# Three PSUM banks for the maximum pass; transposed row maxima in the banks of the score products

**Trace summary.** How to read it: one execution, slowest core, us unless ns; L and a number is a source line. 1 busy time by engine, 2 the same in 40 slices (tenths; PEclk the granted TensorE clock), 3 DMA queues, 4 the chain that set the end, 5 groups by cost and what they waited for, 6 DMA issues and landing times.

```text
span 587.1 us, 10179 instructions
## 1 busy us (share of the span) xinstructions
PE 503.0 (86%) x2770; PEld 309.8 (53%) x2770; DVE 378.7 (65%) x1104; ACT 305.5 (52%) x754; POOL 250.8 (43%) x426
## 2 busy tenths in 40 slices
PE   2999689699999999999798699999988999279990
PEld 1556344334645545545445353543427889279990
DVE  7351598468778778788577569978812767125563
ACT  2723246535846737648535553674845665136650
POOL 7342055246346354354253225477310334764451
PEclk9975599899999999999999799999977999779996
DMA  5069917997626608518606421656412000153123
GB/s 169 18 162 281 316 31 180 161 108 165 133 49 145 142 21 203 110 44 188 140 20 161 100 56 29 145 154 263 113 42 75 21 26 30 52 149 104 34 71 119
DMA packets 55095, 66.47 MB, mean 113 GB/s; under 512 B 20768, under 2 KB 39200, under 8 KB 54912
## 3 DMA queue, kind: packets, MB, share of 16 engines
q1 hardware_dynamic: 52032, 60.54, 43.6%
q0 software_dynamic: 2496, 5.13, 2.6%
q10 hardware_dynamic: 512, 0.13, 0.1%
HBM read 23.04 MB, written 16.95 MB: 68 GB/s over the span
## 4 chain that ended last, share of the span: by engine, by line
PE 59%; DVE 12%; DMA 11%; issue 8%; ACT 4%; POOL 4%; SPq 3%; ACTq 0%; DVEq 0%; POOLq 0%
PE bank L1392 11%; PE bank L1427 10%; PE bank L1413 8%; PE bank L1624 5%; DMA stack<-mrow 4%; PE bank L1320 4%; DVE m L1004 4%; POOL slot_x L640 3%; DVE bank L1009 3%; PE bank L1616 2%; PE bank L1324 2%; PE bank L1603 1%; DMA slot_x<-xe,slot_i 1%; DMA stack<-content 1%; PE bank L1436 1%
## 5 line engine op out<-in xcount | busy, mean ns | idle before, releaser
L783 ACT ACTIVATE probs<-bank 128x512 f32<-128x512 f32 (+3 forms) x384 | 171.4, 492 | 141.9 <-PE bank L1413 139.3
L1392 PE MATMUL bank<-stack 120*128 120x512 f32 (+2 forms) x384 | 151.6, 404 | 16.5 <-DVE m L1009 8.4
L1413 PE MATMUL bank<-stack 121*128 121x512 f32 (+2 forms) x384 | 150.7, 421 | 10.2 <-DMA stack<-mrow 7.5
L672 POOL TENSOR_SCALAR_AFFINE_SELECT probs<-probs 128x128 f32<-128x128 f32 x256 | 73.1, 298 | 140.7 <-ACT probs L783 138.3
L1392 PEld LDWEIGHTS bank<-stack 120*128 120x128 f32 x384 | 74.5, 195 | 98.6 <-DVE m L1009 42.4
L1004 DVE TENSOR_REDUCE m<-bank 128x1 f32<-128x512 f32 x128 | 88.1, 688 | 19.6 <-PE bank L1392 18.9
L1413 PEld LDWEIGHTS bank<-stack 121*128 121x128 f32 x384 | 71.1, 192 | 54.6 <-ACT probs L783 29.7
L1009 DVE CUSTOM_DVE_ANT_0 bank<-bank,mask 128x128 f32<-128x128 f32 (+3 forms) x128 | 62.3, 506 | 34.5 <-PE bank L1392 33.9
L1009 DVE CUSTOM_DVE_ANT_0 bank<-bank,mask,m 128x128 f32<-128x128 f32 (+3 forms) x128 | 71.1, 555 | 15.5 <-PE bank L1392 7.2
L1427 PE MATMUL bank<-probs,vals 128*9 128x512 f32 (+3 forms) x768 | 80.6, 500 | 0.1
L1242 DVE TENSOR_TENSOR hid<-bank,sg 128x352 f32<-128x352 f32 x46 | 24.1, 524 | 31.0 <-ACT sg L895 21.1
(11 more groups left out here) (170 smaller groups left out, 728.3 us busy)
## 6 DMA issues: line engine op xcount, KB each, us to landing
stack<-rot_kh SPq DMA_DIRECT2D x64, 128.0 KB, 2.4
stack<-rot_qh SPq DMA_DIRECT2D x64, 128.0 KB, 2.4
stack<-content SPq DMA_DIRECT2D x16, 384.0 KB
stack<-rot_kl SPq DMA_DIRECT2D x32, 128.0 KB, 2.4
content<-probs SPq DMA_DIRECT2D x8, 512.0 KB, 5.4
stack<-rot_ql SPq DMA_DIRECT2D x32, 128.0 KB, 2.6
slot_x<-mask SPq DMA_DIRECT2D x2, 1472.0 KB, 16.6
gu_in<-gate_up SPq DMA_DIRECT2D x8, 352.0 KB, 5.9
```

The lines of the kernel that those rows point to most:

```text
L672: pool.affine_select(out=tri_p, in_=tri_p, compare_op=ALU.is_ge, fill=0.0, base=0, pattern=[[1, P]], channel_multiplier=-1).then_inc(maske ...
L783: act.activation(probs[c][:, j, p_off(c, kt):p_off(c, kt) + width], ST[(before(c, j) + kt) % len(ST)][:, at:at + width], ACT.Exp, scale=SC ...
L1392: pe.matmul(MX[n % len(MX)][:, 0:width], qs[p][0:QK, j, q0:q0 + P], ks[p][0:QK, j, k0:k0 + width], start=True, stop=True).then_inc(mx_done, 1)
L1413: pe.matmul(ST[n % len(ST)][:, 0:width], ks[p][0:QK + 1, j, P * kt:P * kt + P], qs[p][0:QK + 1, j, q0:q0 + width], start=True, stop=True). ...
```

**Old kernel.**

| | before |
|---|---|
| median of 3 runs | 591.43 us (591.23 to 593.39) |
| the profiled execution | 588.82 us, span 587.1 us |
| TensorE matmul busy | 503.0 us, 86% |
| VectorE busy | 378.7 us, 65% |
| ScalarE busy | 305.5 us, 52% |
| GpSimd busy | 250.8 us, 43% |

**Computes.**

```python
q = jnp.concatenate([q_content, q_rope], axis=-1)      # 8 + 32 wide per head
k = jnp.concatenate([k_content, k_rope], axis=-1)
scores = jnp.einsum('bhqd,bhkd->bhqk', q, k) * scale
scores = jnp.where(causal[None, None], scores, -jnp.inf)
attn = jax.nn.softmax(scores, axis=-1)
out = jnp.einsum('bhqk,bhkd->bhqd', attn, v)
```

**Modification.** The maximum pass gets a third bank. The bank that held only the transposed maxima is now one of the three of the score products, and each transposition takes one turn in their rotation. `score_banks` walks through TensorE's program order, gives each score product and each transposition the next of the three banks, and notes the use three before it, whose reader (an exponential, or the copy to `mrow`) must be done. The early wait for `conl` goes from 5 to 6, since the second transposition now lands in another bank of the stage before.

```diff
--- before.py
+++ after.py
@@ -79,6 +79,22 @@
     return nxt, n, turned, nxt and n >= 2
 
+def score_banks(banks):
+
+    order = [(0, 1, m) for m in range((LEAD - 2) // KT)]
+    for u in range(UNITS):
+        for s in range(ITEMS):
+            for k in range(SLOTS):
+                order += [(u, 0, before(s // HG, s % HG) + kt) for kt in SCORES[s // HG][k]]
+                _, _, m, nxt = plan(s, k)
+                if m is not None and not (nxt and u == UNITS - 1):
+                    order.append((u + nxt, 1, m))
+    place = {use: i % banks for i, use in enumerate(order)}
+    older = {use: order[i - banks] if i >= banks else None for i, use in enumerate(order)}
+    return place, older
 
 PRODUCTS = {(q // 2, 3 * (q % 2)): q for q in range(8)}
@@ -228,8 +244,9 @@
         token = part(2 * TB).rearrange("p (k t o) -> p k t o", k=2, o=1)
 
         bank = [ctx.enter_context(nc.psum_tensor(f"bank{i}", [P, CH], F32)) for i in range(8)]
-        MX, ST = bank[0:2], bank[2:5]
-        PV, MT, WK = bank[5], bank[6], bank[7]
+        MX, ST = (bank[0], bank[1], bank[4]), (bank[6], bank[2], bank[3])
+        PV, WK = bank[5], bank[7]
+        place, older = score_banks(len(ST))
 
         GB, UB, XB, YB, HB = bank[0:2], bank[2:4], bank[4], bank[5], bank[6]
 
@@ -381,6 +398,22 @@
         def pv_before(u):
             return QUADS * u - 2 * KT if u > 0 else 0
 
+        def score_bank(u, n):
+            return ST[place[u, 0, n]]
+
+        def turn_bank(u, m):
+            return ST[place[u, 1, m]]
+
+        def wait_older(eng, use):
+
+            if older[use] is None:
+                return
+            u, turned, n = older[use]
+            if turned:
+                eng.wait_ge(mrow_ok, 8 * u + n + 1)
+            else:
+                eng.wait_ge(exp_done, PER_UNIT * u + n + 1)
+
         @block.sync
         def _(sp):
 
@@ -760,7 +793,7 @@
                 act.wait_ge(mt_done, 8 * v + m + 1)
 
                 wait(act, ld_m[(m - 2) % HG], 32 * v + 16 * (m // HG) + (16 if m % HG >= 2 else 0))
-                act.activation(mrow[:, m % 2, :], MT[0:KT, 0:P], ACT.Copy, scale=-1.0).then_inc(mrow_ok, 1)
+                act.activation(mrow[:, m % 2, :], turn_bank(v, m)[0:KT, 0:P], ACT.Copy, scale=-1.0).then_inc(mrow_ok, 1)
 
             def max_row(v, m):
 
@@ -781,7 +814,7 @@
                     act.wait_ge(pv_done, (pv_before(u) - KT if c == 0 else pv_before(u)) + kt + 1)
 
                 act.activation(probs[c][:, j, p_off(c, kt):p_off(c, kt) + width],
-                               ST[(before(c, j) + kt) % len(ST)][:, at:at + width], ACT.Exp,
+                               score_bank(u, before(c, j) + kt)[:, at:at + width], ACT.Exp,
                                scale=SCALE).then_inc(exp_done, 1)
 
             def pv_copy(v, c):
@@ -1396,8 +1429,8 @@
                 c, j = m // HG, m % HG
                 wait(pe, mx_read, PER_UNIT * u + before(c, j) + WORK[c])
 
-                wait(pe, mrow_ok, 8 * u + m)
-                pe.transpose(MT[0:KT, 0:P], m4[:, j, :], ident[:, :]).then_inc(mt_done, 1)
+                wait_older(pe, (u, 1, m))
+                pe.transpose(turn_bank(u, m)[0:KT, 0:P], m4[:, j, :], ident[:, :]).then_inc(mt_done, 1)
 
             def score(u, c, j, kt):
 
@@ -1408,9 +1441,9 @@
                 if kt == 0:
                     pe.wait_ge(ld_m[j], 32 * u + 16 * (c + 1))
 
-                wait(pe, exp_done, PER_UNIT * u + n + 1 - len(ST))
+                wait_older(pe, (u, 0, n))
                 q0 = CH * c + CH - width
-                pe.matmul(ST[n % len(ST)][:, 0:width], ks[p][0:QK + 1, j, P * kt:P * kt + P],
+                pe.matmul(score_bank(u, n)[:, 0:width], ks[p][0:QK + 1, j, P * kt:P * kt + P],
                           qs[p][0:QK + 1, j, q0:q0 + width], start=True, stop=True).then_inc(st_done, 1)
 
             def quad(u, c, kt):
@@ -1491,7 +1524,7 @@
                 if n >= KT + 1 and (n - 1) % KT == 0:
                     if n == KT + 1:
 
-                        pe.wait_ge(conl, 5)
+                        pe.wait_ge(conl, 6)
                     turn_max(0, n // KT - 1)
```

**Forecast.** The prediction took TensorE, nearly filled in the attention units, as the bound, so only its real stops at the maximum pass could be gained: 591.4 - 5 - 2 + 3 = 587.4 us. It predicted 587.5 us, range 579 to 596.

**After the run.** Change in run time: +0.83%.

The changed kernel took 597.2 us (median of 20 runs, 592.92 to 604.92), the kernel before 591.43 us in its 20 runs beside them (588.72 to 596.77). The ratio is 1.0083, with a 95% interval of 1.0056 to 1.011: slower by 0.8%, some 5 us. The ratio leaves disturbed runs of both kernels out, so it is not the quotient of the medians. The forecast was 587.5 us, and faster; the time lies outside the range of 579 to 596.

What follows compares the result with a forecast made beforehand.

Steps and rivals of the forecast that it cites:

- TensorE is nearly filled in the attention units: Between 100 and 460 us TensorE is busy 59.73 and 59.57 of two 60 us stretches; only its real stops can be gained.
- The third maximum bank brings 7 us: Maximum pass, waits for VectorE: about 5 us of the 8.0 us open idle time removed, plus about 2 us of hidden waits.
- The turn in the score banks gives back 3 us: Scores behind a transposition have one bank less; half of 64 transposes at 0.1 us open each lose about 3 us.
- The strongest way to the other side: Score products wait for ScalarE's in-order copy: 64 turns at 0.2 us against 7 us less, about 597 us; chance of slower 0.24.

**Why the forecast of a faster kernel was wrong.**

The cause of the measured outcome: the transposed maxima, 4 x 128 numbers, now sit in a score bank until ScalarE, which works in order and has the exponentials of the slot in front of it, copies them out. TensorE, which is also in order, then stops at the score product that wants this bank. With nothing moved but this copy, to the head of the slot, the changed kernel went from 1.0083 to 0.9913 of the kernel before, and its steady unit from 43.0 to 41.41 us. A second, smaller part comes from the same sharing: the transposition now needs a score bank itself and stops until an exponential has left it, 1.1 us in a steady unit, which the early copy does not remove.

A steady unit here is one of the three attention units at the full clock, from 156 to 279 us in the kernel before, 41.0 us each. In it the sharing alone (two maximum banks, the eighth bank unused) cost 2.6 us, of which 1.4 went when the copy was moved (43.64 to 42.25 us) and all but 0.3 when a fourth bank joined the rotation (41.29 us). The third maximum bank gave back 0.6 us (43.64 to 43.0 us, the unit of the changed kernel). The three steady units of the changed kernel took 6.6 us more than those before (2.0, 2.8 and 1.9 us), most of the 7.7 us between the two profiled spans.

| maximum banks | transposed maxima | copy | ratio to before | steady unit |
|---|---|---|---|---|
| 2 | own bank | late (kernel before) | 1 | 41.0 us |
| 2 | own bank | early | 0.9963 (0.9921 to 1.0005) | 41.0 us |
| 2 | in three score banks | late | 1.0117 (1.0035 to 1.0199) | 43.6 us |
| 2 | in three score banks | early | 1.0047 (1.0011 to 1.0084) | 42.3 us |
| 2 | in four score banks | late | 0.9989 (0.9953 to 1.0026) | 41.3 us (one of three 42.6) |
| 3 | in three score banks | late (the change) | 1.0083 (1.0056 to 1.011) | 43.0 us (one of three 43.8) |
| 3 | in three score banks | early | 0.9913 (0.9867 to 0.996) | 41.4 us (at the full clock) |

Point by point:

- *TensorE is nearly filled in the attention units, so only its true stops count.* Right for the change itself: its busy time in a unit did not move (40.71 and 40.66 us); the length of the unit moved by its idle time. With the sharing alone it holds less well: of the 2.6 us more, 1.0 stand as busy time (41.73 us), which is modelled, so some stops do not show as idle time. The Trainium skill says in "Perfetto Trace Analysis", section "Optimization Strategy", that a gap that repeats on the engine that should be saturated can mean that there is too little SBUF or PSUM for the next tile. The trace agrees: idle time of TensorE in a unit rose from 0.3 to 2.3 us with three banks for scores and transposed maxima together, and the kernel with four had 0.6.
- *The third maximum bank brings 7 us.* It depends on the copy. The idle time of the array before the maximum products fell by 9.2 us over the run, more than forecast, but idle time came up elsewhere. With the late copy, as in the change, adding this bank to the kernel that only shares went from 1.0117 to 1.0083, some 2 us, with intervals that overlap, and 0.6 us in a steady unit; so here the term was too large. With the early copy it went from 1.0047 to 0.9913, some 8 us, with intervals apart, and 0.8 us in a steady unit (42.25 to 41.41 us). Part of what moved is waits for VectorE: with two banks, product n cannot start before product n - 2 has been read, and the transposition behind it needs just that read, so it never waits for VectorE. With three banks TensorE can run ahead to the transposition and stop there for VectorE, 4.5 us over the run.
- *The turn in the score banks gives back 3 us: half of the 64 transpositions at 0.1 us each.* This is the step that failed: the term was mis-sized. The sharing alone measured +1.17% of 593 us, about 7 us (interval 2 to 12 us), and its three steady units alone 7.8 us, 2.6 us for 8 transpositions or 0.33 us for each. The whole times alone would leave room for 3 us; the units do not. From 4 us faster to 5 us slower, some 4 us of the miss are this term and some 5 the bank's beside the late copy. The forecast priced one more exponential of 492 ns in front of the second score of a pair, mostly hidden. It left out how long the bank is held: a transposition ended at 200.93 us, its copy began at 202.35. The trace of the kernel before already had this: there a copy began 1.1 us after its transposition ended, on average over the 64, as here (end at 236.99, copy at 238.06).

```profile
236.72 0.27 PE L1400 MATMUL bank<-ident,m 128*4 128x128 f32 x1
...
238.06 0.25 ACT L763 ACTIVATE mrow<-bank 4x128 fp32r<-4x128 f32 x1
```

  It also left out that the transposition itself now waits for a score bank. The profile names an exponential for 4.0 us of this, in 6 waits; with the waits that it puts down to VectorE though the maxima were ready, it is 7.3 us of idle array over the run.
- *The strongest way to the other side: the turn stands until ScalarE's in-order queue reaches the copy, 64 times 0.2 us, 597 us.* This is the mechanism that happened, and it was given a chance of 0.24. That its time is also the measured one (597.2 us) is in part luck: it took 13 us for the turns and 7 for the bank, where the runs gave some 7 and 2. The Trainium skill, in "PSUM — Partial Sum Buffer", section "Engine vs sequencer instructions", calls the queues of ScalarE and VectorE strict FIFO. The trace agrees with its 1.42 us between the transposition's end and the copy, in which three exponentials finished. The program order of ScalarE was in the source: the copy stood behind the exponentials of the slot after. Reading that order, with the 1.1 us above, would have spoken for this side.
- *A rival cause, the transposition's stop for VectorE, was tried and fell.* With the transposition one slot later the waits that name VectorE went from 24.3 to 3.9 us, and the kernel took 610.86 us, 1.0311 of before (1.0225 to 1.0397), with 35.7 us of waiting for the copy instead of 22.4. With the early copy the stop stayed (25.0 us) and the loss went.

What stays open: with three maximum banks and the early copy the kernel was 0.9% faster than before, though its steady unit was 0.4 us longer (41.41 us). So that gain lies outside the steady units. Its profiled execution had a lower clock in the later units, and the place was not shown. Two stretches of it at the clock of before are shorter: the first unit (40.3 us against 41.4) and the stretch from the first to the last copy of the last unit (34.8 us against 37.8). The last full unit of the change took 55.4 us against 50.9 (from first copy to first copy), in part at a lower clock (0.85 against 1.00 from 340 to 380 us); the stretch behind it was shorter (35.8 us against 37.8), and how much of either is the change's is not settled.

**What to carry to other kernels.**

A bank that joins a rotation costs by how long its reader holds it, not by the size of what is in it: look in the reader's program order for what stands in front of the read, and move that read up, before sharing. The time from write to read can be had from the trace before the change. A use that joins a rotation also waits for it: ask what must leave the bank before it. Where an instruction waits for several semaphores, check the releaser that the profile names against the program; here it named VectorE for stops whose maxima were ready. Price such a change in several steady units, most of which repeated to 0.2 us here, rather than from sums of waits over the whole run, most of which lie hidden under matmuls.

**What the runs showed that was not expected.**

Taking a wait away made the kernel slower still: with the transposition one slot later it no longer waited for VectorE, and the ratio to before went from 1.0083 to 1.0311; its copy came behind more exponentials in two places of a unit, which fits but was not tested alone. The waits of maximum products and their loads for VectorE changed by 39 us over the run (72.0 to 32.9) while the third bank moved the unit by tenths of a microsecond. And at the full clock most steady units repeat closely: three units of the sharing kernel with the late copy took 43.64 us each, three of the one with the early copy 42.23 to 42.25. But the changed kernel and the one with four shared banks each had one of three longer, by 0.8 and 1.4 us, with a stop that the profile does not explain.
